# Normalized tiles with the column outside and the four rows inside

### Which function is being tuned?

```python
def _L0_conv_ref(x, weight):
    causal_mask = jnp.tril(jnp.ones((H, W), dtype=bool))
    xm = jnp.where(causal_mask, x, 0)
    y = conv_general_dilated(xm, weight[:, None], strides=(1, 1), padding=((5, 0), (5, 5)), groups=C)
    return jnp.where(causal_mask, y, 0)

def _L1_conv_ref(qk_dots, W1, b1, W2, b2, W3, b3):
    pos = jnp.arange(-n + 1, n)[:, None]
    table = relu(relu(pos @ W1 + b1) @ W2 + b2) @ W3 + b3
    idx = jnp.arange(n)[:, None] - jnp.arange(n)[None, :] + (n - 1)
    return qk_dots + jnp.transpose(table[idx], (2, 0, 1))

def _gn(v, G=8, eps=1e-5): ...   # mean and variance of 2 channels together

x = x + _L0_conv_ref(_gn(x), L0_conv_weight)
x = x + _L1_conv_ref(_gn(x), W1, b1, W2, b2, W3, b3)
```

### What was edited?

The tile `xn` becomes `[column][row]` in each partition, the row innermost. The norm becomes one instruction for any width, writing its elements 16 bytes apart; the mask reads and writes them 16 bytes apart; the transposes read 128 neighbouring elements as before. A transposed piece then has partition 4 c + k, so that the weight rows are loaded to every fourth partition, and the 2 x 4 edge values stand on 8 neighbouring partitions and move in one transfer, not four.

```diff
-        xn = sb("xn", [P, NB3, NPC, K, XC], f32)
+        xn = sb("xn", [P, NB3, TIN, K], f32)
...
-                    sp.dma_start(wstage[XC * k:XC * (k + 1), k:k + TR, :], taps_v[chan(g, c)]
+                    sp.dma_start(wstage[k:P:K, k:k + TR, :], taps_v[chan(g, c)]
...
-                whole, rest = divmod(width, XC)
-                to = xn[:, n % NB3, :, :, :].rearrange("p i k c -> p k i c")
                 x0 = STEP * t
-                last = nc.scalar.activation(to[:, :, 0:whole, :], slot(c, b)[:, :, x0:x0 + XC * whole].rearrange(
-                    "p k (i c) -> p k i c", c=XC), ACT.Identity, bias=col(normp, 1), scale=col(normp, 0))
-                if rest:
-                    last = nc.scalar.activation(to[:, :, whole, 0:rest], slot(c, b)[:, :, x0 + XC * whole:x0 + width],
-                                                ACT.Identity, bias=col(normp, 1), scale=col(normp, 0))
-                last.then_inc(diag_normed if is_diag[n] else xn_ready, 1)
+                nc.scalar.activation(xn[:, n % NB3, 0:width, :].rearrange("p c k -> p k c"),
+                                     slot(c, b)[:, :, x0:x0 + width], ACT.Identity, bias=col(normp, 1), scale=col(normp, 0)
+                                     ).then_inc(diag_normed if is_diag[n] else xn_ready, 1)
...
-                        act.wait_ge(edge_copied, 16 * K * (NEDGE * g + edges_before(n)))
+                        act.wait_ge(edge_copied, 16 * (NEDGE * g + edges_before(n)))
...
-                for k in range(K):
-                    act.dma_start(halo[XC * k:XC * k + w, t + 1, :, 0, :],
-                                  XT[XC * k + col:XC * k + col + w, n % NB3, :, piece_i, P:P + 2]
-                                  ).then_inc(edge_copied, 16)
+                act.dma_start(halo[0:K * w, t + 1, :, 0, :], XT[K * col:K * (col + w), n % NB3, :, piece_i, P:P + 2]
+                              ).then_inc(edge_copied, 16)
...
-                v = xn[:, n % NB3, :, :, :]
-                m = mask_at(b, t, 0, TIN)
-                m = bass.AP(m.tensor, m.offset, [m.ap[0], [-XC, NPC], [1, K], [-1, XC]])
-                nc.gpsimd.tensor_tensor(v, v, m, ALU.mult).then_inc(xn_ready, 1)
+                v = xn[:, n % NB3, :, :].rearrange("p c k -> p k c")
+                nc.gpsimd.tensor_tensor(v, v, mask_at(b, t, 0, TIN), ALU.mult).then_inc(xn_ready, 1)
...
-                    last = nc.tensor.transpose(psT[m][:, i, :], xn[:, m, i, :, :].rearrange("p k c -> p (k c)"), ident[:, :])
+                    last = nc.tensor.transpose(psT[m][:, i, :], xn[:, m, XC * i:XC * (i + 1), :].rearrange("p c k -> p (c k)"), ident[:, :])
```

More of the change, by code:

```diff
@@ L923, in _ @@
             nc.gpsimd.memset(ident[:, :], 0.0).then_inc(const_ready, 1)
-            nc.gpsimd.memset(xn[:, :, :, :, :], 0.0).then_inc(const_ready, 1)
+            nc.gpsimd.memset(xn[:, :, :, :], 0.0).then_inc(const_ready, 1)
             nc.gpsimd.memset(wstage[:, :, :], 0.0).then_inc(const_ready, 1)
@@ L953, in halo_from @@
                     if n > e and (c, t) == (TILES[e][0], TILES[e][2] + 1):
-                        wait_alone(pool, edge_copied, 16 * K * (NEDGE * g + edges_before(n)))
+                        wait_alone(pool, edge_copied, 16 * (NEDGE * g + edges_before(n)))
                 nc.gpsimd.tensor_copy(XT[:, n % NB3, :, :, 0:2], halo[:, t, :, :, :]).then_inc(halo_in, 1)
```

### What does the profiler show before the change?

One profiled execution on the slowest core, in us unless ns is written; L12 is line 12 of the kernel. 1 busy time (PEld: TensorE's weight loads), 2 busy tenths in 40 slices (PEclk: granted clock), 3 DMA queues, 4 the chain that ended last, 5 costly groups with the idle time before them and its releaser, 6 DMA issues.

```text
span 2926.2 us, 81475 instructions
## 1 busy us (share of the span) xinstructions
PE 2044.5 (70%) x28880; PEld 1944.5 (66%) x28880; DVE 2305.1 (79%) x4167; ACT 1674.6 (57%) x3051; POOL 1158.7 (40%) x1988
## 2 busy tenths in 40 slices
PE   4098887876677776777768876787767778888600
PEld 0098877776677776777657776776767777787500
DVE  6788888788778888789788887878987886767624
ACT  2066665656466665666456565575656666676621
POOL 1033234534335343543345344353434534454433
PEclk9999998999788898999889897899989998899855
DMA  8885749998699987989789997999889895878798
GB/s 260 293 303 164 285 149 382 364 328 329 241 367 350 367 323 293 376 326 358 277 334 363 326 345 252 367 363 358 311 315 370 332 349 197 311 255 295 280 342 331
DMA packets 316269, 916.61 MB, mean 313 GB/s; under 512 B 39280, under 2 KB 39280, under 8 KB 313936
## 3 DMA queue, kind: packets, MB, share of 16 engines
q1 hardware_dynamic: 201952, 595.03, 56.9%
q10 hardware_dynamic: 114048, 318.80, 28.7%
HBM read 594.18 MB, written 319.68 MB: 312 GB/s over the span
## 4 chain that ended last, share of the span: by engine, by line
DMA 38%; DVE 26%; issue 15%; PE 8%; ACT 6%; POOL 2%; SPq 2%; ACTq 1%; DVEq 0%; POOLq 0%
DMA ubuf<-in_x 11%; DMA out<-kept_c_band 9%; DVE entries L724 9%; DMA out<-ubuf 7%; PE psY L1036 6%; DVE kept_c_band L863 4%; DVE XT L696 4%; DMA ubuf<-out 4%; DMA abuf<-in_x 3%; DVE psY L709 3%; DMA kept_c_band<-in_x 3%; DVE kept_c_band L711 2%; ACT junk L582 2%; PE psT L1022 2%; ACT XT L560 2%
## 5 line engine op out<-in xcount | busy, mean ns | idle before, releaser
L1036 PEld LDWEIGHTS psY<-wsplit,XT 128*128 128x128 f16 x25920 | 1658.2, 103 | 291.7 <-DVE band L711 87.1
L1036 PE MATMUL psY<-wsplit,XT 128*128 128x168 f16 (+5 forms) x25920 | 1680.7, 226 | 233.7 <-DVE kept_c_band L711 98.8
L696 DVE TENSOR_TENSOR XT<-psT,XT 128x512 f16<-128x512 f32 x720 | 491.8, 683 | 372.4 <-ACT XT L560 370.5
L1022 PE MATMUL psT<-ident,xn 128*128 128x128 f32 x2880 | 500.9, 301 | 355.3 <-POOL xn L940 261.1
L560 ACT CAST XT<-psT 128x512 f16<-128x512 f32 x720 | 414.1, 575 | 455.6 <-PE psT L1022 260.1
L971 POOL TENSOR_TENSOR ubuf<-ubuf,bias 128x1024 f32<-128x1024 f32 x184 | 415.4, 2258 | 573.4 <-ACT ubuf L602 572.5
L724 DVE BATCH_NORM_STATS2 entries<-abuf 128x6 f32<-128x512 f32 x928 | 589.5, 682 | 62.4 <-DMA abuf<-in_x 61.3
L940 POOL TENSOR_TENSOR xn<-xn,mask 128x512 f32<-128x512 f32 x336 | 422.8, 1258 | 517.7 <-ACT xn L545 439.5
L1022 PEld LDWEIGHTS psT<-ident,xn 128*128 128x128 f32 x2880 | 331.6, 151 | 369.4 <-POOL xn L940 263.5
L545 ACT ACTIVATE xn<-kept_c_band,normp 128x512 f32<-128x512 f32 (+2 forms) x496 | 398.5, 803 | 109.3 <-DMA kept_c_band<-in_x 75.8
L963 POOL COPY halo<-XT 128x16 f16<-128x16 f16 x720 | 209.8, 291 | 634.1 <-DVE XT L696 619.3
(11 more groups left out here) (76 smaller groups left out, 445.0 us busy)
## 6 DMA issues: line engine op xcount, KB each, us to landing
abuf<-in_x SPq DMA_DIRECT2D x464, 512.0 KB, 7.3
out<-ubuf ACTq DMA_DIRECT2D x288, 512.0 KB, 6.4
kept_c_band<-in_x SPq DMA_DIRECT2D x112, 1024.0 KB, 7.8
out<-kept_c_band ACTq DMA_DIRECT2D x112, 1024.0 KB, 7.8
ubuf<-in_x SPq DMA_DIRECT2D x192, 512.0 KB, 6.3
band<-in_x SPq DMA_DIRECT2D x48, 1024.0 KB, 9.7
out<-band ACTq DMA_DIRECT2D x48, 1024.0 KB, 7.9
ubuf<-out SPq DMA_DIRECT2D x96, 512.0 KB, 6.6
```

What stands on the lines that cost most here:

```text
L696: nc.vector.tensor_tensor(XT[:, n % NB3, 1, :, 2:P + 2], psT[n % NB3][:, :, :], XT[:, n % NB3, 0, :, 2:P + 2], ALU.subtract).then_inc(lo_r ...
L1022: last = nc.tensor.transpose(psT[m][:, i, :], xn[:, m, i, :, :].rearrange("p k c -> p (k c)"), ident[:, :])
L1036: last = nc.tensor.matmul(psY[m][:, 0:rows, o + lo_c:o + hi_c], XT[:, m, xp, i, 2 - sh:2 - sh + P], wsplit[:, c, wp, K * sh:K * sh + rows, ...
```

### How long did it take before?

| | value |
|---|---|
| median of 3 runs | 2928.14 us (2927.49 to 2932.59) |
| the profiled execution's own time | 2927.91 us |
| its span | 2926.2 us |
| mean granted TensorE clock | 0.878 |
| VectorE busy | 2305.1 us, 79% |
| TensorE matmuls busy | 2044.5 us, 70% |
| ScalarE busy | 1674.6 us, 57% |
| GpSimd busy | 1158.7 us, 40% |
| short norm instructions (line 548) | 64, medians 416 and 432 ns |
| DMA | 916.61 MB, mean 313 GB/s |
| chain that ended last | DMA 38%, VectorE 26%, issue 15%, TensorE 8%, ScalarE 6%, GpSimd 2% |

### Did it help?

Slower: a run takes 1.3% more time than it did.

The changed kernel takes 2966.3 us (median of 4 runs, 2964.28 to 2970.3) against 2927.81 us (4 runs, 2923.3 to 2932.59): a ratio of 1.0133, with a 95% interval of 1.0114 to 1.0152. It is 38 us slower. The kernel before was run again beside the experiments: 2930.52 us (median of 25 runs) beside the first four, 2929.21 us (9 runs) beside the last two.

A forecast was written before the change was run, and what follows sets the result against it. No single engine was taken to hold the kernel: VectorE 79% busy, DMA engines close to full, the tile pipeline broken by waits. 2928 - 27 (edge) - 3 (norm) = 2898 us, between 2862 and 2950 us.

The forecast's parts named there:

- the norm would become faster: ScalarE's norm of 512 elements: 817 ns would fall to 716 ns if the three-level pattern drops the extra cost.
- ScalarE has room, so its time counts little: ScalarE, 57% busy and mostly waiting: of the time won on its norms only 3 us counted.
- a 99 us change of its work: ScalarE's norms: 72 us from 720 at 0.1 us each, and 27 us from 64 short instructions gone.
- The strongest way to the other side: GpSimd mask in diagonal tiles, half as long again: 210 us more work, kernel about 2955 us; slower overall 0.24.
- The prediction's rival: Elements written and read 16 bytes apart are slower, priced on the GpSimd mask: about 2955 us; slower overall 0.24.
- The edge transfer: Edge copy, one per channel in 16: issue ends 2.4 us sooner, at most 38 us, some 27 us on the path.
- the premise, that the landing moves with the last issue: Edge copy: one transfer's issue ending 2.4 us sooner shortens ScalarE's waits, 61.9 us in all, by some 27 us.
- The weights and their order: Weights and their loads only change partitions: 0 us.

The follow-up runs named there:

- the first four: Changed kernel with norm side by side 1.0001, mask side by side 1.0085, both 0.9966; kernel before with one edge transfer 1.0042.
- the last two: Kernel before with only the norm's writes 16 bytes apart, ratio 1.0083; changed kernel with four edge transfers in place of one, ratio 1.0223.

### Why was the prediction wrong?

The forecast was 2898 us, 30 us faster; the change made the kernel 38 us slower, ratio 1.0133 (1.0114 to 1.0152).

**The main cause is the norm's writes on ScalarE, 16 bytes apart: 1331 ns for 512 elements in place of 817 ns.** With the norm alone writing side by side and all else as changed, the kernel took 2928.35 us against 2930.52 us, a ratio of 1.0001, so that the norm's writes make up 38 us beside the other edits. The reverse test, the kernel before with only these writes spread, took 2946.68 us against 2929.21 us, a ratio of 1.0083 (1.0054 to 1.0112), with the same 1331 ns: 24 us by the ratio, 17 us by the medians. Some 9 us of the difference between the two figures stand at the start of four groups, in a pause of ScalarE that the trace does not explain.

**The step that failed first: the norm would become faster.** It was argued that the norm took 0.1 us more than the time worked out from the engine's longer instructions, and that the fourth level of its pattern was the reason. With a three-level pattern and side-by-side writes it took 817 ns again, and with 16 bytes between the writes 1331 ns at three levels and at four, so the levels cost nothing. The 0.1 us lies most likely in the operands, which the sum had not looked at: the instructions that it compared take one operand per partition (a scale or a bias), and the norm takes both. The one long instruction of this trace that also takes both, on 4096 neighbouring elements, took 3800 ns, and less 0.833 ns an element that leaves 387 ns; the norm leaves 817 - 427 = 390 ns, the instructions with one operand 289 ns (3278 - 2989). This rests on a single instruction and was not tested by a run. What counted in the new pattern was the distance of its writes. By the slope between 160 and 512 elements an element costs 1.83 ns at 16 bytes, against (817 - 494) / 384 = 0.84 ns before, by the slope between 128 and 512. The Trainium skill, Advanced Engine Details and Errata, section Memory Cachelines, says that SBUF has 16-byte lines and that two hits in a line are needed to hide its latency; the trace agrees for ScalarE's writes, where every element fell in another line. The Trainium skill, SBUF — State Buffer, section Door 1: The DMA port swizzle, says in its note on these lines that each access that crosses to a new line pays a penalty, which agrees, and that one can stride "4 fp32" for free; here that was not so, and the measurement decides.

**The second: ScalarE has room, so its time counts little.** The engine was busy 57% of the span, and only 3 us of a 99 us change of its work were put on the path. In fact 284 us more of its work, nearly all of it the norm's, cost 24 to 38 us. About 15 us of this it paid through order. ScalarE also issues the stores, and some of SyncE's loads wait until such a store has landed. Between tiles 63 and 72 of each group (numbered 0 to 89) the DMA engines had been full, at 396 GB/s in the fourth group. In all six middle groups of every kernel with side-by-side norm writes a store was issued there 0.3 to 2.4 us ahead of a 1 MB load, and it landed after 5.9 to 8.3 us; in all six of every kernel with the spread writes it was issued 0.1 to 0.5 us behind the load, and it landed after 9.2 to 10.0 us. The loads that wait for it left some 4 us later, and in the group that was looked at closely ScalarE itself stood 7.54 us for one of them in place of 4.45 us. The four kernels with the slow norm lose 15 to 16 us there, those without it 1 us at most. The order was not changed by itself in a run, so this part is read from the traces. These 15 us are nearly the whole loss of the kernel with the spread writes alone, 18 us in its profiled execution. The changed kernel loses more: set against the one with the norm side by side, whose profiled execution was 49 us ahead over the tiles, 16 us stand in this stretch, 24 us in tiles 0 to 27 and 9 us in tiles 27 to 63. Of the 24 us some 9 are the pause named above, and the path of the rest was not isolated.

**The strongest way to the other side was named, with the wrong engine in front.** The prediction's rival was that elements 16 bytes apart are slower, priced at 2955 us by a GpSimd mask half as long again. That total lies near the measured 2966 us by luck, as most of the loss came from another engine. The mask did become longer, 1258 to 1623 ns on average, 29% and not 50%, and TensorE's wait for it grew from 261.1 to 330.1 us. But with the changed kernel's mask alone put side by side only 14 us came back (ratio 1.0085), and with the norm already side by side it was worth 10 us (1.0001 to 0.9966). The Trainium skill, GPSIMD Engine Reference, section Performance pitfalls for Q7 kernels, gives about 1.9 cycles an element against 2.9 for SBUF reads more than 8 bytes apart. The trace agrees in direction, with 1129 against 1425 ns in the median, 26% more. The same distance was never priced for ScalarE, which did it 720 times and not 336, and that was the omission.

**The edge transfer: its wait hardly shrank, and the total moved elsewhere.** The edge values of a band's last tile are copied by one transfer in place of four, and the forecast gave this 27 us because a single issue ends 2.4 us sooner. The issues did shrink, from 2.86 to 0.84 us, but the time from the first issue to the split that waits for the landing stayed the same, 5.53 against 5.57 us. ScalarE's wait went from 61.9 to 58.1 us with this step alone, and in the changed kernel it was 46.4 us with one transfer and 54.3 us with four, so the step is worth 4 to 8 us of waiting: the premise, that the landing moves with the last issue, fell. The totals do not follow the wait. One transfer alone on the kernel before is 0.4% slower (1.0016 to 1.0068), 11 to 12 us, while four in place of one in the changed kernel are 0.9% slower (ratio 1.0223 against 1.0133), 26 us. In both a pause of ScalarE grew in which no edge is waited for: between the second and third split of the four groups whose stages are entered by the jump back of the kernel's loop, ScalarE stands with no releaser in the profile. From split to split it is 9.5 us on average before and 14.1 us with one transfer alone, 18 us lost in all, more than the whole loss; it is 10.5 us in the changed kernel and 15.3 us with four transfers there, and 12 of the 26 us are left of it when the next split is counted in. Another 14 us of the 26 stand in tiles 72 to 89. What makes the pause longer or shorter was not tested, so no fixed gain for the edge can be given, and the 26 us are no proof of the 27 that were forecast.

**The weights and their order: no cost, as forecast, within what was measured.** With norm and mask side by side, all the rest of the change, the new partition order included, came to a ratio of 0.9966, 10 us faster; this holds the single transfer and the 64 short norm instructions as well, and they were not told apart.

### What carries over to other kernels?

Before a layout is turned, write down the byte distance between neighbouring elements for every engine that writes or reads the tile, and price each one: a tidier access pattern with fewer instructions can double the cost of an element. Where the order is free, let the innermost loop run over neighbouring bytes; the mask did so with the same values and its mean time got 268 of the added 365 ns back. When an instruction is compared with another, compare its operands too, and not only its elements and pattern. An engine at 57% is not free if its queue also issues stores that other queues wait for: look at the stretches in which the DMA engines are full, and at what is issued just ahead of what. And before a total is put down to an edit, set the two timelines side by side: an edit to one step can lengthen a pause in which that step has no part.

### What was not expected of the hardware?

- Writes of fp32 16 bytes apart took ScalarE 1.83 ns an element against 0.84 ns, 1331 against 817 ns for a 4 x 128 tile.
- The number of levels in the pattern (four or three) made no difference to ScalarE: 817 ns for both.
- A mask multiply that goes 4 neighbouring elements at a time took GpSimd 1182 ns in the median, near the 1129 ns of 32 at a time; at 16 bytes apart it took 1425 ns.
- An ACTIVATE with a scale and a bias per partition left 387 to 390 ns beside 0.833 ns an element, with one of the two 289 ns.
- One small transfer of 8 partitions was waited for as long as four of 2 partitions issued one after the other: 5.57 and 5.53 us after the first issue starts.
- A store issued just behind a 1 MB load took 9.2 to 10.0 us to land, just ahead of it 5.9 to 8.3 us.
- A pause of ScalarE after the loop's jump back, with no releaser in the profile, made 9.5 us from split to split into 14.1 us when three small DMA issues an edge were taken out of one kernel, and 10.5 into 15.3 us when three were put into another.
- A single edge transfer in place of four made one kernel 0.4% slower and another 0.9% faster.
